# The end of the last batch: two tiles in spare slots, rows closed 18 matmuls apart, a new way to the row scale

**Profiler page.** How to read it: one execution, slowest core, us unless ns; L and a number is a source line. 1 busy time by engine, 2 the same in 40 slices (tenths; PEclk the granted TensorE clock), 3 DMA queues, 4 the chain that set the end, 5 groups by cost and what they waited for, 6 DMA issues and landing times.

```text
span 719.8 us, 9326 instructions
## 1 busy us (share of the span) xinstructions
PE 704.2 (98%) x3086; PEld 579.6 (81%) x3086; DVE 432.4 (60%) x582; ACT 328.1 (46%) x432; POOL 119.6 (17%) x156
## 2 busy tenths in 40 slices
PE   7999999999999999999999999999999999999993
PEld 4888888888888888888888888888888888888882
DVE  4433474566855578455775548655585556845658
ACT  5544454444444454444454444543454444544432
POOL 0030010002300042000410004100041000504006
PEclk9999999999999999999999999999999999999997
DMA  7524235353253533525244442534326352363201
GB/s 252 205 100 163 88 114 208 103 162 127 90 204 123 168 102 97 223 102 163 99 161 159 131 160 83 215 139 139 123 93 228 109 165 105 113 224 102 73 15 58
DMA packets 28752, 98.83 MB, mean 137 GB/s; under 512 B 3522, under 2 KB 3650, under 8 KB 27714
## 3 DMA queue, kind: packets, MB, share of 16 engines
q1 hardware_dynamic: 26210, 90.79, 37.0%
q0 software_dynamic: 2240, 7.34, 2.6%
q10 hardware_dynamic: 288, 0.52, 0.2%
HBM read 90.25 MB, written 8.39 MB: 137 GB/s over the span
## 4 chain that ended last, share of the span: by engine, by line
PE 96%; DVE 2%; DMA 1%; issue 1%; SPq 0%; ACT 0%; DVEq 0%
PE h_bank L230 16%; PE h_bank L232 16%; PE h_bank L231 16%; PE row_bank L232 16%; PE row_bank L230 16%; PE row_bank L231 16%; DMA w_raw<-weights_dram 1%; DVE stats L461 0%; DVE rows L455 0%; DVE turned_rows L581 0%; DMA expert<-experts_dram 0%; DVE result L488 0%; DVE w_low L559 0%; DVE crossed L471 0%; SPq L159 0%
## 5 line engine op out<-in xcount | busy, mean ns | idle before, releaser
L443 DVE TENSOR_TENSOR w_low<-w_raw,w_high 128x1024 fp32r<-128x1024 f32 x126 | 154.4, 1226 | 163.3 <-ACT w_high L330 163.3
L330 ACT CAST w_high<-w_raw 128x1024 fp32r<-128x1024 f32 x126 | 132.5, 1052 | 160.2 <-PE row_bank L232 159.4
L230 PE MATMUL h_bank<-x_high,w_high 128*128 128x512 f32 x512 | 200.0, 391 | 2.4 <-DVE w_low L559 2.4
L232 PE MATMUL h_bank<-x_high,w_low 128*128 128x512 f32 x512 | 199.8, 390 | 0.0
L231 PE MATMUL h_bank<-x_low,w_high 128*128 128x512 f32 x512 | 199.8, 390 | 0.0
L230 PE MATMUL row_bank<-w_high,h_high 128*128 128x512 f32 x512 | 199.2, 389 | 0.0
L231 PE MATMUL row_bank<-w_low,h_high 128*128 128x512 f32 x512 | 199.2, 389 | 0.0
L232 PE MATMUL row_bank<-w_high,h_low 128*128 128x512 f32 x512 | 199.2, 389 | 0.0
L335 ACT ACTIVATE hidden<-h_bank,bias 128x512 f32<-128x512 f32 x128 | 88.3, 690 | 201.9 <-PE h_bank L232 201.9
L448 DVE TENSOR_TENSOR h_low<-hidden,h_high 128x512 fp32r<-128x512 f32 x128 | 88.6, 692 | 108.2 <-ACT h_high L338 107.9
L230 PEld LDWEIGHTS h_bank<-x_high,w_high 128*128 128x128 f32 x512 | 96.4, 188 | 23.1 <-DVE w_low L559 3.1
(11 more groups left out here) (47 smaller groups left out, 252.8 us busy)
## 6 DMA issues: line engine op xcount, KB each, us to landing
w_raw<-weights_dram SPq DMA_DIRECT2D x126, 512.0 KB, 3.3
x_residual<-x_rows_dram SPq DMA_DIRECT2D x8, 1024.0 KB, 5.8
x_raw<-xT_dram SPq DMA_DIRECT2D x30, 256.0 KB, 5.2
out_dram<-result POOLq DMA_DIRECT2D x28, 256.0 KB, 2.4
param<-params_dram SPq DMA_DIRECT2D x8, 768.0 KB, 7.9
w_raw<-weights_dram SPq DMA_DIRECT2D x4, 256.0 KB, 5.3
out_dram<-result SPq DMA_DIRECT2D x4, 256.0 KB, 2.0
x_raw<-xT_dram ACTq DMA_DIRECT2D x2, 256.0 KB, 3.4
```

The source lines that it names most:

```text
L230: pe.matmul(bank, s_high, m_high, start=first, stop=False)
L232: return pe.matmul(bank, s_low, m_high, start=False, stop=last)
L330: act.copy(w_high[:, slot, :], w_raw[:, slot, :]).then_inc(w_high_ready, 1)
L443: dve.tensor_tensor(w_low[:, slot, :], w_raw[:, slot, :], as_f32(w_high[:, slot, :]), ALU.subtract).then_inc(w_split, 1)
```

**Old kernel.**

| | before |
|---|---|
| time, median of 3 | 720.37 us (720.18 to 721.06) |
| profiled execution: its own time, its span | 721.63 us, 719.8 us |
| TensorE busy | 704.2 us (98%), 3086 matmuls, granted clock 0.991 |
| VectorE busy | 432.4 us (60%) |
| ScalarE busy | 328.1 us (46%) |
| GpSimd busy | 119.6 us (17%) |
| chain that ended last | TensorE 96%, VectorE 2%, DMA 1%, issue 1% |

**Task.**

```python
h = gelu(einsum('bsh,bhi->bsi', x, Wi[e]) + bi[e])      # 512 -> 2048
r = einsum('bsi,bih->bsh', h, Wo[e]) + bo[e] + x        # 2048 -> 512
y = (r - mean(r)) * rsqrt(var(r) + 1e-12) * gamma[e] + beta[e]
# then pairs of columns are rotated by the batch's angles theta and phi
out = [y0*ct + y1*st, -y0*st + y1*ct, y2*cp + y3*sp, -y2*sp + y3*cp]
```

**Modification.** In the last batch alone:

- tiles 14 and 15 (weights and hidden) get two spare slots of their own, so their splits wait for no older tile;
- the four hidden sums of tiles 12 to 15 follow each other, and the shares of tiles 10 to 15 are then added row block by row block, 18 matmuls each;
- the finish of the batch before is spread over 12 tiles (three steps per row block) instead of 16, and the adding of the bias moves to tiles 8 to 11;
- a row block is read from its bank with the residual added and the sum of each row taken in the same instruction; ScalarE squares the centred rows and sums the squares; GpSimd makes the scale from that with two operations on one column; VectorE does all the passes over the rows, each block from start to store before the next.

```diff
         w_raw = sb("w_raw", [P, RING, TILE_W], F32)
-        w_high = sb("w_high", [P, RING, TILE_W], F32R)
-        w_low = sb("w_low", [P, RING, TILE_W], F32R)
+
+        w_high = sb("w_high", [P, RING + SPARES, TILE_W], F32R)
+        w_low = sb("w_low", [P, RING + SPARES, TILE_W], F32R)
         hidden = sb("hidden", [P, RING, S], F32)
-        h_high = sb("h_high", [P, RING, S], F32R)
-        h_low = sb("h_low", [P, RING, S], F32R)
+        h_high = sb("h_high", [P, RING + SPARES, S], F32R)
+        h_low = sb("h_low", [P, RING + SPARES, S], F32R)
...
+        squares = sb("squares", [P, H], F32)
+        row_total = sb("row_total", [P, SB], F32)
+        minus_mean = sb("minus_mean", [P, SB], F32)
+        square_total = sb("square_total", [P, SB], F32)
...
+        def split_slot(b, t):
+
+            if copy_of(b) and isinstance(t, int) and t >= TILES - SPARES:
+                return RING + t - (TILES - SPARES)
+            return t % RING
...
-                if s < SB - 1:
-                    sp.wait_ge(rows_shifted, s + 1)
-                else:
-                    sp.wait_ge(normalized, SB * (BATCHES - 1) + 1)
+                sp.wait_ge(normalized, SB * (BATCHES - 1) + s + 1)
...
+            def sum_hidden(b, t, slot, w_slot=None):
+                w_slot = slot if w_slot is None else w_slot
...
                     mm = three_products(h_bank[:, slot, :],
-                                        (w_high[:, slot, cols], w_low[:, slot, cols]),
+                                        (w_high[:, w_slot, cols], w_low[:, w_slot, cols]),
                                         (x_high[:, k, :], x_low[:, k, :]), k == 0, k == KC - 1)
                 mm.then_inc(hidden_summed, 1)
...
                         add_tile(b, g * RING + (j - LAG), (j - LAG) % RING)
                 for j in range(RING):
                     t = TILES - RING + j
-                    sum_hidden(b, t, j)
-                    if t - LAG < TILES - RING or not last:
+                    sum_hidden(b, t, j, split_slot(b, t))
+                    if not last:
                         add_tile(b, t - LAG, (j - LAG) % RING)
                 if not last:
 
                         close_rows(b, s, range(EARLY, TILES))
                 else:
 
-                    pe.wait_ge(h_split, TILES * b + EARLY)
-                    for s in range(SB // 2):
-                        for t in range(TILES - RING, EARLY):
-                            add_share(t % RING, s, False, False)
-                    for s in range(SB // 2):
-                        close_rows(b, s, range(EARLY, TILES))
-                    for s in range(SB // 2, SB):
-                        close_rows(b, s, range(TILES - RING, TILES))
-
-
+                    for s in range(SB):
+                        for t in range(TILES - RING - LAG, TILES):
+                            if s == 0:
+                                pe.wait_ge(h_split, TILES * b + t + 1)
+                            mm = add_share(split_slot(b, t), s, False, t == TILES - 1)
...
                     act.wait_ge(x_landed[k], 16 * (b + 1))
                     act.copy(x_high[:, k, :], x_raw[:, k, :]).then_inc(x_high_ready, 1)
 
-            def high_w(b, group, slot):
+            def high_w(b, group, slot, to=None):
 
                 act.wait_ge(w_landed[slot], 16 * (GROUPS * b + group + 1))
-                act.copy(w_high[:, slot, :], w_raw[:, slot, :]).then_inc(w_high_ready, 1)
-
-            def activate(b, e, t, slot):
+                act.copy(w_high[:, slot if to is None else to, :], w_raw[:, slot, :]) \
+                    .then_inc(w_high_ready, 1)
+
+            def activate(b, e, t, slot, to=None):
 
                 act.wait_ge(hidden_summed, TILES * b + t + 1)
                 act.activation(hidden[:, slot, :], h_bank[:, slot, :], ACT.Gelu,
                                bias=bias[:, bass.ds(TILES * e + t, 1)]).then_inc(hidden_ready, 1)
                 act.wait_ge(hidden_ready, TILES * b + t + 1)
-                act.copy(h_high[:, slot, :], hidden[:, slot, :]).then_inc(h_high_ready, 1)
+                act.copy(h_high[:, slot if to is None else to, :], hidden[:, slot, :]) \
+                    .then_inc(h_high_ready, 1)
...
+                if last:
+                    for t in range(TILES - RING, TILES):
+                        if t + LAG < TILES:
+
+                            high_w(b, GROUPS - 1, (t + LAG) % RING, split_slot(b, t + LAG))
+                        activate(b, e, t, t % RING, split_slot(b, t))
+                    return
...
-            def scale_turned(s):
-
-                act.wait_ge(rows_turned, s + 1)
-                act.wait_ge(rstd_ready, SB * (BATCHES - 1) + s + 1)
-                act.activation(unshifted[:, s, :], turned_rows[:, s, :], ACT.Copy,
-                               scale=rstd[:, s:s + 1]).then_inc(rows_scaled, 1)
-
-            for s in range(SB - 1):
-                act.wait_ge(moments_ready, SB * (BATCHES - 1) + s + 1)
-                act.activation(minus_centred[:, s, :], rows[:, s, :], ACT.Identity,
-                               bias=moments[:, s, 0:1], scale=-1.0).then_inc(centred, 1)
-                if s > 0:
-                    scale_turned(s - 1)
-            scale_turned(SB - 2)
+            for s in range(SB):
+                act.wait_ge(mean_ready, s + 1)
+                act.activation(squares[:], rows[:, s, :], ACT.Square, bias=minus_mean[:, s:s + 1],
+                               accum_out=square_total[:, s:s + 1]).then_inc(squares_totalled, 1)
...
-            def low_w(b, t, slot):
-
+            def low_w(b, t, slot, to=None):
+                to = slot if to is None else to
                 dve.wait_ge(w_high_ready, TILES * b + t + 1)
-                dve.tensor_tensor(w_low[:, slot, :], w_raw[:, slot, :], as_f32(w_high[:, slot, :]),
+                dve.tensor_tensor(w_low[:, to, :], w_raw[:, slot, :], as_f32(w_high[:, to, :]),
                                   ALU.subtract).then_inc(w_split, 1)
 
-            def low_h(b, t, slot):
+            def low_h(b, t, slot, to=None):
+                to = slot if to is None else to
                 dve.wait_ge(h_high_ready, TILES * b + t + 1)
-                dve.tensor_tensor(h_low[:, slot, :], hidden[:, slot, :], as_f32(h_high[:, slot, :]),
+                dve.tensor_tensor(h_low[:, to, :], hidden[:, slot, :], as_f32(h_high[:, to, :]),
                                   ALU.subtract).then_inc(h_split, 1)
...
             def rotate_rows(b, s):
                 n = SB * b + s + 1
-                if copy_of(b):
-                    n = SB * b + 1
                 dve.wait_ge(scaled, n)
...
 
-            def batch(b, former, last=False):
+            def last_batch(b, former):
+
+
+                for s in range(SB):
+                    take_rows(former, s)
+                for t in range(TILES):
+                    slot = t % RING
+                    ahead = t + LAG
+                    if ahead >= TILES - SPARES and ahead < TILES or t < LAG:
+                        low_w(b, ahead, ahead % RING, split_slot(b, ahead))
+                    low_h(b, t, slot, split_slot(b, t))
+                    if LAG <= t and ahead < TILES - SPARES:
+                        low_w(b, ahead, ahead % RING)
+                    if t < 3 * SB:
+                        finish[t % 3](former, t // 3)
+                    if 2 * SB <= t < 3 * SB:
+                        add_bias(b, t - 2 * SB)
...
-            batch(BATCHES - 1, BATCHES - 2, last=True)
-
-            def turn_shared(s):
-
-                dve.wait_ge(crossed_ready, s + 1)
-                dve.wait_ge(direct_ready, s + 1)
-                for i in range(2):
-                    op = dve.tensor_tensor(pairs(turned_rows[:, s, :])[:, :, i],
-                                           pairs(turned_rows[:, s, :])[:, :, i],
-                                           pairs(minus_crossed[:, s, :])[:, :, 1 - i], ALU.subtract)
-                op.then_inc(rows_turned, 1)
-
-
-
-            b = BATCHES - 1
-            for s in range(SB - 1):
-                take_rows(b, s)
-                take_moments(b, s)
-                dve.wait_ge(moments_ready, SB * b + s + 1)
+            last_batch(BATCHES - 1, BATCHES - 2)
+
+            def close(b, s):
+
+
+                n = SB * b + s + 1
+                dve.wait_ge(residual_ready, n)
+                dve.wait_ge(rows_summed, n)
+                dve.scalar_tensor_tensor(out=rows[:, s, :], in0=row_bank[:, s, :], scalar=1.0,
+                                         in1=x_residual[:, s, :], op0=ALU.mult, op1=ALU.add,
+                                         accum_out=row_total[:, s:s + 1]).then_inc(rows_totalled, 1)
+                dve.wait_ge(rows_totalled, s + 1)
+                dve.tensor_scalar(minus_mean[:, s:s + 1], row_total[:, s:s + 1], -1.0 / H, None,
+                                  ALU.mult).then_inc(mean_ready, 1)
+                dve.wait_ge(mean_ready, s + 1)
```

(78 more changed lines are left out.)

**Outcome.** Run time went down by 0.55%.

| | before | after |
|---|---|---|
| time, median of 5 | 720.4 us (720.18 to 721.06) | 716.34 us (715.57 to 717.72) |
| ratio, 95% interval | | 0.9945 [0.9934, 0.9956] |
| profiled execution: its own time, its span | 721.63 us, 719.8 us | 716.13 us, 714.1 us |
| activation of tile 0 of the last batch, from the span's start | 623.64 us | 622.19 us |
| from there to the end of the last matmul | 84.22 us | 85.23 us |

The two spans differ by 5.7 us, but 1.45 us of that lies ahead of the last batch, which the change does not touch: in the first 20 us the profile before shows a mean granted TensorE clock of 0.91, so a part of it at the lower of the two levels (1.2 instead of 2.4 GHz), the one after 1.00.

The account below looks back on a forecast made before the run. TensorE bounds the last batch until its last matmul, then VectorE's closing. Tail 7.3 us (0.1 handover, 4.2 row, 0.5 backlog, 2.5 store) instead of 11.9 gains 4.6; a 0.4 stall leaves about 4.2: 716.2 us, between 714.9 and 717.9.

Parts of the forecast that it names:

- VectorE's closing of the last row blocks: End of the last batch: spreading VectorE's closing work ahead of the last matmul gains 4.6 us, about 4.2 us net.
- the tail: From the last matmul to the end: 7.3 us instead of 11.9, made of handover, last row, backlog and store.
- that match: Last batch: rows end 4.08 us apart, VectorE needs about 4.1 us per row and should nearly keep pace.
- the turn of the last block: VectorE's turn in the closing: 1.70 us beside GpSimd's full-tile work, 0.75 us once such tiles are gone.
- the backlog: After the last matmul: 0.5 us carried over from the three rows before.
- the last row: After the last matmul: 4.2 us of VectorE work for the row, before 2.5 us for the store.
- TensorE's waits: Four hidden sums in a row: tile 13's weights just arrive; tile 14's come at 686.3, wanted at 685.9, stalling about 0.4 us.
- The way to the slower side: The square's path to the row scale makes rows cost 6 us, backlog adds 5.7, time about 722; slower has chance 0.02.

**Why the prediction was right, and which of its terms were not.**

The forecast was 716.2 us (714.9 to 717.9); measured were 716.34. The main cause is the one that it named: VectorE's closing of the last row blocks moved ahead of the last matmul. From the reading of the first row block to the last result VectorE needs 16.3 us now and needed 16.2 before, but 4.16 us of that come behind the last matmul instead of 9.47. So the tail, from the last matmul to the end, fell from 11.94 to 6.68 us, 5.26 us less, and TensorE gives 1.01 us of that back by ending later. Net 4.25 us in the traces, 4.06 us in the medians.

In what follows, the closing of a row block on VectorE is the take (the block is read from its bank, the residual added), two scalings, the turn (the columns of a pair are mixed) and the result (times the row scale, the reciprocal deviation, plus the shift).

**The new closing needs the spread.** The forecast put a row block every 4.08 us against about 4.1 us of VectorE work and read the gain from that match. The four combinations, from the activation of tile 0 of the last batch to the end, with the tail in brackets:

| | closing as before | new closing |
|---|---|---|
| row blocks 6, 12, 12 matmuls apart | 96.16 us (11.94) | 95.99 us (11.77) |
| row blocks 18 matmuls apart | 94.06 us (8.85) | 91.91 us (6.68) |

With the new closing alone the kernel took 720.12 us, a ratio of 1.0001 [0.9986, 1.0016]: the first block is taken only 6.7 us before the last matmul ends, four blocks at 3.95 to 3.99 us each queue up on VectorE, and the fourth starts 5.2 us after the last matmul. With the spread alone (the spare slots, TensorE's order and the finish of the batch before as in the change) it took 718.94 us: the spread takes 3.09 us off the tail by itself, but the last block still needs 6.20 us from take to result. The lower row of the table also carries the 1.0 us that TensorE loses. Both together save 4.25 us where the two alone add up to 2.27.

**The pace is the point of the row sums and squares.** With the statistics of the rows put back on VectorE as instructions of their own and all else kept, a block took 4.65 us instead of fitting into 4.08, and the tail grew from 6.68 to 9.08 us: 1.7 us from three blocks behind schedule, 0.67 us in the last block.

**GpSimd out of the way.** The forecast took the turn of the last block from 1.70 to 0.75 us when GpSimd has no tile-sized operation; it takes 0.77. The cause was tested by itself: with the spread alone, and GpSimd's tile operations in the closing cut to one column, the turn went from 1.70 to 0.76 us and the tail from 8.85 to 7.85. The rest of the distance to 6.68 us is, by the rows, two differences of 0.7 us in the last block (the statistics on VectorE and the turn of the block before, which stood in the middle of the last one), less 0.14 us that the result now waits for the row scale. The Trainium skill, page "SBUF — State Buffer", section "Who interferes with whom", says that a VectorE instruction with two inputs in SBUF and a GpSimd instruction that reads SBUF contend, and one waits. The traces agree: the turn has two such inputs and goes from 0.76 to 1.70 us.

**Mis-sized: the backlog.** The forecast added 0.5 us for rows that queue up, and 4.2 us for the last row. The backlog is nil, because a block costs VectorE 3.95 to 3.99 us where blocks follow back to back (measured with the new closing alone), a little less than the 4.08 us between blocks; the last row took 4.05. The tail was forecast as 7.3 us and is 6.68.

**Mis-sized the other way: TensorE's waits.** The forecast had one stall, 0.4 us at tile 14, whose weights wait behind a turn, a result and a bias pass of VectorE; it measured 0.45. It missed a second of 0.57 us at tiles 7 and 8: the shorter finish brings the tables that GpSimd makes for the last batch forward, onto VectorE's subtraction for hidden tile 6, which took 5.00 us instead of 0.69. With the tables cut to 4 of 512 columns the subtraction took 0.69 us again and exactly 0.57 us went. With the finish and its bias passes spread over 16 tiles again, both stalls went: the last matmul came 84.20 us after tile 0 (84.22 before the change, 85.23 with it), and tile 0 to the end took 90.87 us. So both stalls need the shorter finish (or, at tile 14, the earlier bias passes that go with it); the four hidden sums in a row alone do not make them. The two mis-sizings, 0.6 us each, cancel by luck; the total was closer than its terms.

**The way to the slower side** was, in the forecast, 6 us per row if ScalarE's squares and GpSimd's row scale took longer than VectorE's own passes. That path is indeed the longer one, but by 0.07 us only, in the last row: the scale is ready at 710.74 us, the turn ends at 710.67. No wait of ScalarE for a table shows in the rows, where the squares start with the mean and take 0.72 us; GpSimd's two operations took 0.57 and 0.74 us. The forecast's price for this way, 722 us, counted the backlog of three rows and left out that the last row would be longer too: 1.8 us more, less the 0.5 of backlog already in the sum, would make it about 723.

**What to carry to other kernels.**

At the end of a kernel, compare the time of one block on the finishing engine with the distance at which the blocks are delivered. Here the tail shrank to one block only with the first below the second: 3.96 us against 4.08 left nothing over, 4.65 against 4.08 carried 1.7 us into the tail. Spreading the delivery alone took 3.09 of the 5.26 us off the tail, the new closing alone 0.17. And when work is moved earlier, look at what other engines start because of it: here a store brought forward by some 5.5 us put GpSimd's tables on top of a split that TensorE was waiting for, at a cost of 0.57 us. That earlier finish bought nothing that the traces show: with it undone and the rest of the change kept, the end came 1.04 us sooner.

**What the hardware showed.**

- A two-input subtraction of VectorE (0.69 us alone) that started 0.42 us ahead of four GpSimd operations in a row, by the trace's times, ended 0.55 us after the fourth: 5.00 us. In the kernel before, a two-input split that started in the middle of the same operations took 1.40 us instead of 1.23, and there GpSimd waited: the operation that followed took 2.02 us instead of 1.04. Why the one was held through all four and the other was not stays open; it was not tried. The Trainium skill, page "SBUF — State Buffer", section "SBUF: two separate sides", has the one of the two that starts first hold the shared port pair for the whole instruction while the other is blocked. The split in the kernel before agrees; for the subtraction the measurement differs: the one whose recorded start came first waited, and through four instructions. Whether the recorded starts give the order at the port is not shown. The split and GpSimd's operation beside it, before:

```profile
660.00 1.40 DVE L443 TENSOR_TENSOR w_low<-w_raw,w_high 128x1024 fp32r<-128x1024 f32 x1 [1.59 <-ACT w_high L330]
660.27 2.02 POOL L636 TENSOR_TENSOR gain_direct<-param,cos 128x512 f32<-128x512 f32 x1
```

- The sum along a row that comes with an instruction is a small instruction of its own: 0.08 us on VectorE, 0.19 us on ScalarE. The Trainium skill, page "VectorE: DVE Perf Modes", section "Two Vector instructions with no wait between them", counts such an operation as two instructions on VectorE; the trace agrees.
- GpSimd's one-column addition took 0.18 us in the middle of the last batch after the change (at 638.96 us) with VectorE idle, and 0.57 us (at 672.17) where a two-input pass of VectorE had started 0.17 us before it. The first one-column operation of the new row scale, beside such a pass, took 0.55 to 0.57 us in all four blocks. Where the pass had started only 0.05 to 0.06 us ahead, in the kernel before at 705.33 and 702.94, the addition took 0.19 and 0.18 us.
